# Regrouping TensorE's instruction order in two attention stages: score products together, value products last

## What was changed

For every group TensorE's program now has three products by key, then the pending transposition (in the second group), one piece of `stage_a`, the remaining products by key, the remaining pieces of `stage_a`, and then the value products of the group before. Before, value products stood after the third product by key, and pieces of `stage_a` stood on both sides of them. On ScalarE the copy of the finished sums moves from after the third exponential of a chunk to after the fourth. The work itself is the same.

```diff
-                            stage_b(h, e, c, grp[0])
+                            for u in grp[:3]:
+                                stage_b(h, e, c, u)
                             if gi == 1 and not first:
                                 transpose_out(*prev)
-                            stage_b(h, e, c, grp[1])
                             for a in a_here[:1]:
                                 stage_a(*a_at, a)
-                            stage_b(h, e, c, grp[2])
+                            for u in grp[3:]:
+                                stage_b(h, e, c, u)
+                            for a in a_here[1:]:
+                                stage_a(*a_at, a)
                             if gi:
                                 values(h, e, c, groups[gi - 1])
                             elif not first:
                                 values(*prev, groups[-1])
-                            for a in a_here[2:]:
-                                stage_a(*a_at, a - 1)
-                            for u in grp[3:]:
-                                stage_b(h, e, c, u)
-                            for a in a_here[1:2]:
-                                stage_a(*a_at, a_here[-1])
...
                                 prob(h, e, c, u)
-                                if u == 2 and not first:
+                                if u == groups[0][-1] and not first:
                                     sums_out(*prev)
```

## What the kernel has to compute

```python
attn = jnp.einsum('bnhd,bmhd->bhnm', q, k) * SCALE
attn = jax.nn.softmax(attn, axis=-1)
sa = jnp.einsum('bhnm,bmhd->bnhd', attn, v).reshape(Bx, Nx, C)
...
attn_c = jnp.einsum('bnhd,bshd->bhns', qc, kc) * SCALE
attn_c = jnp.where(context_mask[:, None, None, :], -jnp.inf, attn_c)
attn_c = jax.nn.softmax(attn_c, axis=-1)
ca = jnp.einsum('bhns,bshd->bnhd', attn_c, vc).reshape(Bx, Nx, C)
```

## Where the time went without the edit

| | before |
|---|---|
| time, median of 3 | 3838.01 us |
| the profiled execution's own time | 3830.62 us |
| its span | 3828.9 us |
| TensorE busy | 3220.9 us (84%) |
| VectorE busy | 2769.0 us (72%) |
| ScalarE busy | 2350.7 us (61%) |
| self attention, 2300 to 2900 us: TensorE, VectorE, ScalarE busy | 574.13, 475.84, 427.98 us; granted clock 0.98 |
| cross attention, 3340 to 3640 us: TensorE, VectorE, ScalarE busy | 297.64, 225.30, 211.74 us; granted clock 1.00 |

### Profiler output for the unedited kernel

How to read it: one execution, slowest core, us unless ns; L and a number is a source line. 1 busy time by engine, 2 the same in 40 slices (tenths; PEclk the granted TensorE clock), 3 DMA queues, 4 the chain that set the end, 5 groups by cost and what they waited for, 6 DMA issues and landing times. The chain is left out here.

```text
span 3828.9 us, 68401 instructions
## 1 busy us (share of the span) xinstructions
PE 3220.9 (84%) x18645; PEld 1334.2 (35%) x18646; DVE 2769.0 (72%) x8967; ACT 2350.7 (61%) x3716; POOL 312.5 (8%) x1081
## 2 busy tenths in 40 slices
PE   5675788878888788837976999999986999999989
PEld 5453333333333333315541222222233222222246
DVE  3565999899989999834246888888865777777731
ACT  1343888787887788811124777777752677777731
POOL 1110000000000000001000000000010000000011
PEclk8887898898989999968987999999997999999989
DMA  3623000000000000000033111111104111111100
GB/s 132 194 64 125 16 9 9 9 10 16 10 9 9 17 9 9 2 5 33 1 114 91 30 30 29 29 29 29 30 1 131 35 32 26 26 26 28 25 1 22
DMA packets 128333, 139.13 MB, mean 36 GB/s; under 512 B 49988, under 2 KB 108208, under 8 KB 127509
## 3 DMA queue, kind: packets, MB, share of 16 engines
q1 hardware_dynamic: 122869, 129.87, 12.0%
q10 hardware_dynamic: 5152, 5.71, 0.5%
HBM read 85.30 MB, written 49.69 MB: 35 GB/s over the span
## 5 line engine op out<-in xcount | busy, mean ns | idle before, releaser
L975 DVE TENSOR_REDUCE part_max<-ps 128x1 f32<-128x1024 f32 (+1 forms) x1024 | 1103.0, 1104 | 313.5 <-PE ps L874 310.3
L949 ACT ACTIVATE work<-ps 128x512 f32<-128x512 f32 (+1 forms) x1856 | 1017.2, 597 | 347.9 <-PE ps L886 296.8
L886 PE MATMUL ps<-q_stack,k_stack 99*128 99x512 bf16 (+1 forms) x1856 | 659.2, 390 | 7.3 <-ACT work L949 5.6
L1293 ACT ACTIVATE work<-ps 128x512 f32<-128x512 f32 (+1 forms) x832 | 465.3, 600 | 196.6 <-PE ps L1191 195.8
L899 PE MATMUL ps<-work,v_head 128*32 128x512 f32 (+1 forms) x3712 | 534.6, 607 | 5.6 <-ACT work L949 3.7
L874 PE MATMUL ps<-k_short,q_short 49*128 49x512 bf16 (+1 forms) x2048 | 425.1, 388 | 64.7 <-DMA k_stack<-k_rows 51.7
L1188 PE MATMUL ps<-q_stack,k_stack 99*128 99x512 bf16 (+1 forms) x832 | 347.0, 417 | 128.7 <-ACT work L1293 119.5
L1353 DVE MAX8 w_cross<-scratch 128x8 f32<-128x80 f32 (+1 forms) x2560 | 413.4, 232 | 53.9 <-ACT scratch L1277 43.5
L1353 DVE MAX8 w_cross<-hT 128x8 f32<-128x80 f32 (+1 forms) x2560 | 421.9, 232 | 34.8 <-ACT hT L1277 33.8
L1167 PE MATMUL ps<-k_stack,q_stack 97*128 97x512 bf16 (+1 forms) x1024 | 235.1, 356 | 135.8 <-ACT scratch L1277 58.4
L1191 PE MATMUL ps<-neg_ident,scratch 128*128 128x128 bf16 (+1 forms) x3328 | 347.2, 230 | 0.0
(11 more groups left out here) (222 smaller groups left out, 3220.4 us busy)
## 6 DMA issues: line engine op xcount, KB each, us to landing
q_stack<-q_rows SPq DMA_DIRECT2D x56, 384.0 KB, 4.0
q_rows<-work SPq DMA_DIRECT2D x32, 384.0 KB, 2.9
q_short<-q_rows SPq DMA_DIRECT2D x64, 192.0 KB, 3.6
k_rows<-work SPq DMA_DIRECT2D x28, 384.0 KB, 2.6
k_stack<-k_rows SPq DMA_DIRECT2D x33, 300.2 KB, 4.1
k_stack<-k_rows SPq DMA_DIRECT2D x24, 384.0 KB, 4.9
q_rows<-work SPq DMA_DIRECT2D x32, 256.0 KB, 2.3
k_rows<-work SPq DMA_DIRECT2D x28, 256.0 KB, 2.9
```

Of the source, the lines that this page charges most:

```text
L886: nc.tensor.matmul(out, k_stack[0:B_ROWS, e, u * P:u * P + w], q_stack[0:B_ROWS, e, c * QC:(c + 1) * QC], start=True, stop=True).then_inc( ...
L949: act.activation(probs[0:w, slot_of(e, c, u), :], ps[0:w, bank_of(e, c, u), :], ACT.Exp).then_inc(p_ok, 1)
L975: nc.vector.reduce_max(part_max[:, c % 2, a:a + 1], s, axis=AX.X).then_inc(a_read, 1)
L1293: act.activation(probs[0:w, slot_of(at, u), :], ps[0:w, bank_of(at, u), :], ACT.Exp).then_inc(p_ok, 1)
```

## Measured

Change in run time: +1.7%.

The changed kernel takes 3901.89 us (median of four runs, 3898.34 to 3903.47), against 3835.78 us before (four runs, 3833.14 to 3846.68). The ratio is 1.0166, with a 95% interval of 1.0144 to 1.0187: 66 us slower. The profiled execution has a span of 3896.6 us.

The account below looks back on a forecast made before the run. TensorE's order was taken to bound both stages: 3838 us, minus 22 in self attention, plus 38 in cross attention, gives 3854 us. The range was 3825 to 3877 us in 8 cases of 10.

Parts of the forecast that it names:

- TensorE has no gap over a tenth of a microsecond before, so its order sets the pace: Both stages: no TensorE gap longer than a tenth of a microsecond while VectorE and ScalarE idle, so TensorE's order sets pace.
- Self attention, one change of kind less per plain group: Self attention, plain groups: six changes of kind become five, each change costing about 0.1 us.
- The group with the transposition saves two changes of kind: Self attention, group with the transposition: about two changes of kind fewer; with plain groups, 0.55 us saved per chunk.
- VectorE runs late after the transposition and costs 0.2 us in the next group: Self attention, after the transposition: the next group's second piece waits some 0.2 us for its buffer, leaving 0.35 us saved.
- The third piece waits 0.85 us in the first group of cross attention: Cross attention, first group: third piece starts 1.7 us after the first, not 0.9; 0.85 us stall, value products behind it.
- The fifth product waits 0.3 us and, through its exponential's slot, the next chunk's third product 0.2 us: Cross attention, last group: fifth product by key about 0.3 us late for the second exponential; next chunk's third product about 0.2.
- Cross attention loses 0.7 us per chunk, 38 us in all: Cross attention: 1.35 us of stalls against 0.65 us saved per chunk; 43 us in all, taken as 38 for overlapping waits.
- The strongest way to a faster time: Rival: VectorE keeps up in self attention, saving 35 us; cross stalls only cancel savings; 3803 us; chance of faster 0.18.

## Looking back

### Why the prediction was right in direction and wrong in size

The prediction said 3854 us (3825 to 3877), 16 us slower than before; it was 3901.89 us, 66 us slower. The main cause of the measured outcome: in the first group of each chunk of cross attention the changed order puts the third piece of `stage_a` directly behind the second, so it waits for VectorE's reduction of the first, 0.84 us in every chunk, with the value products stuck behind it; and behind that wait TensorE's clock fell to 1.2 GHz nine times, which slowed 13 of 60 chunks. With this piece alone put back behind the value products, the 60 chunks give back 80.5 of the 81.7 us that they had lost, and the kernel takes 3811.08 us, ratio 0.9949 to the kernel before. The other waits seem to have a part in the clock: with only the fifth product by key of the last group, and that group's third piece, moved behind the value products, 48.0 of the 81.7 us come back, 24 of them because one chunk instead of 13 has a lower clock, and the kernel takes 3856.02 us.

- TensorE has no gap over a tenth of a microsecond before, so its order sets the pace: nearly right. The trace before has 13 waits of about 0.2 us in cross attention and some of up to 0.8 us in self attention, but TensorE is busy for 644.55 of 650.00 us and 741.63 of 750.00 us there.
- Self attention, one change of kind less per plain group (one without the transposition): right. A plain group fell from 2.86 to 2.75 us. The Trainium skill, "TensorEngine Tiling (Array Packing)", section Key Properties, says that changing the tiling mode drains the engine; the trace agrees, as a product by key followed by another kind costs 0.32 us and one followed by its like 0.22.
- The group with the transposition saves two changes of kind: wrong, in self attention it saved nothing (median 3.45 us against 3.40). The value products now end the group before it, so the copy of the sums on ScalarE comes later, and the transposition starts 0.86 us after the group's first product (0.76 in cross attention) instead of the 0.66 that three products need. With the third piece behind the value products the copy was in time in cross attention, and the group took 3.19 us, against 3.34 in the change and 3.40 before.
- VectorE runs late after the transposition and costs 0.2 us in the next group: it did not happen, that group took 2.75 us like the plain ones. These two misses nearly cancel, but the first group of a chunk gained less than a plain one (2.81 us). The median chunk of self attention gained 0.20 us instead of 0.35; the stage gained 17 us instead of 22, partly because its few long chunks became shorter too.
- The third piece waits 0.85 us in the first group of cross attention: right, 0.84 (the two figures given for it, 1.7 less 0.9, make 0.8).
- The fifth product waits 0.3 us and, through its exponential's slot, the next chunk's third product 0.2 us: right in kind, 0.27 and 0.36 us in the trace. With the fifth product moved behind the value products, in a kernel whose third piece no longer waits, the 60 chunks gain 20.8 us more, 0.35 each.
- Cross attention loses 0.7 us per chunk, 38 us in all: the mis-sized term. The median chunk lost 0.97 us. The three waits came to 1.47 us instead of 1.35, and what the regrouping saved against them to 0.50 us instead of 0.65, since the group with the transposition gained 0.06 us instead of about 0.2. The prediction also lowered 43 us to 38 for waits that hide one another, and little of that kind shows: without the lower clock, the 60 chunks lost 55 us.
- The prediction left the clock out: its sum took all durations at 2.4 GHz, the level of every row it used. The lower clock added 26 us in the profiled execution, about half of the 50 us by which the loss was larger than forecast.
- The strongest way to a faster time, that VectorE keeps up in self attention, which saves 35 us, and that the cross stalls only cancel the changes saved, did not come true: VectorE kept up, but self attention gained 17 us and cross attention lost 82. With the third piece and the fifth product both moved behind the value products the regrouping gains in both stages: 3797.63 us, ratio 0.9904.

### What to carry to other kernels

When products are regrouped by kind to save drains, count for each how many buffers its kind has: two pieces with two buffers may stand together only when the one before both has been read by then, and in an engine that runs in order everything behind the wait is late too. Where groups differ in size, walk through each size; here an order that gained in groups with two pieces lost in groups with three. And a stall that is repeated in a dense stretch of TensorE has to be priced with the clock in view, since it can cost more than its own length: with the third piece put behind the second in the kernel before (3997.38 us), TensorE waited 55.3 us for VectorE at the third pieces, and the lower clock took 94 us more.

### What the runs showed of the hardware

In the change the lower clock came with waits shorter than a microsecond. The longest wait of TensorE in a cross chunk is 0.7 us and it is busy for 650.41 of 705.00 us, yet 13 of 60 chunks have stretches at 1.2 GHz. With the third piece put behind the second in the kernel before (waits up to 1.3 us, busy 755.01 of 820.00 us) it was 38 of 60. With the wait of the third piece removed from the change (busy 622.60 of 640.00 us) it was none, although waits of up to 0.4 us were left. In the change each of the nine falls begins within 0.6 us of the start of the third piece that had waited. Five of them end about with the value products, and four run on into the next chunk, although the engine is dense there: from 3184.80 to 3195.10 us it was busy throughout, at a granted clock of 0.50. In the kernel before with the third piece put behind the second, one chunk of 19.3 us ran wholly at 1.2 GHz, with the engine busy for 19.06 us. Why the clock falls in some chunks and not in others of the same shape stays open. The Trainium skill, "TensorE: Matmul & The Clock Gate", section "A second HAM failure mode: psum-queue depth-cycling", tells of frequent short idle times between groups of products that make the clock go back and forth between its two levels; the trace agrees, with these 13 of 60 chunks.
